# The local layers of an eight-core transformer kernel, cut into two streams of 256 tokens

## The chip, the cores and the metric

The kernel runs on all eight cores of one Trainium2 chip. Each core works on one sequence of 512 tokens with 128 features; the cores share nothing but the weights in memory. The metric is the device time of the slowest core in microseconds, as a median of several executions. A core has five engines with a queue each: TensorE (PE, matrix products into PSUM), VectorE (DVE), ScalarE (ACT), GpSimd (POOL) and SyncE (SP, which issues DMAs here). Each works through its own list of instructions in the order written, and semaphores tie the lists together.

## The reference

The whole computation is four blocks on an input of (8, 512, 128): an attention, a relative-position attention with a mixture of experts, a state-space block, and two layers of local attention with a gated feed-forward. Only the last block is touched:

```
def _layer(x, wqkv, qs, ksc, wo, lg, lb, w1, b1, w2, b2):
    h = shift_token(x)
    q, k, v = split(h @ wqkv)
    q, k = rotary_xpos(l2norm(q) * qs, l2norm(k) * ksc)
    o = local_attention(q, k, v)
    x = x + o @ wo
    h = shift_token(x)
    h = (h - mean(h)) / sqrt(var(h) + 1e-05) * lg + lb
    a, g = split(h @ w1 + b1)
    return x + (a * gelu(g)) @ w2 + b2
for l in range(2):
    x = _layer(x, ...)
x = layernorm(x_before + x)
```

`shift_token` takes half of the features from the token before; there are 8 heads of 64; a window of 64 tokens attends to itself and the window before; `a` and `g` have 341 columns each.

## The kernel before

`phase_local` holds one list per engine, written out by hand, in which features lie on the 128 partitions and tokens along the row. For each of the two layers it does three things over all 512 tokens.

The projections: the input is split into a high and a low half-precision part (`hx_parts`; ACT makes the low 64 features at L2004, DVE the shifted upper 64 at L2094 and the rests at L2096 and L2099). Eight projections (`PROJECTIONS`: four groups of two heads, queries and keys) each take six products of 512 columns on PE (L1772), a plain half and a rotated half in two PSUM banks. ACT squares the plain half (L1968), DVE multiplies both halves with the rotary tables and the scale vector (`turn_halves`, L2053 and L2056), and POOL adds them (L1739). Sums of squares go through PE (`key_norms`, L1789; `query_norms`, L1795), DVE (L2063, L2111) and ACT (`key_inverse`, L1974 and L1976; `query_inverse`, L1980 and L1982); POOL multiplies the keys with the inverse (L1745). Two pairs of banks hold projections, so a projection waits until the one two before it is read. Four value products (L1807) go to ACT (`copy_v`, L1986), and SP copies parts of the values to a shifted place by DMA (L1712, L1714).

The units: eight units per layer, each of 128 tokens and four heads (`UNIT_ORDER`: all token groups of the first four heads, then of the others). Per unit PE makes mask and scores (L1820, L1828), DVE the maximum (L2068, L2074), ACT four exponentials (L1997), DVE the inverse of the sums (L2079), POOL scales the probabilities (L1730), PE turns them (L1843), DVE copies them (L2083), PE weighs the values (L1860), and DVE copies the output (L2089). PE's list runs scores two units ahead. Banks: two score pairs, two for turned probabilities, two for outputs.

The rest: output projection in two halves (L1871), the residual sum (L2140), the shifted input of the norm (L2024 on ACT, L2144 on DVE), small products that shift the biases (L1878), the norm over the features (centre L1887, square L120, variance L1890, Ln L123, Exp L125, scale L2153), then three chunks of hidden columns (up L1896 and L1897, GELU L2030, gate L2158, down L1902) and the sum L2166. ACT loads the GELU table ahead and the other one after (L2026, L2032). Behind layer 1 stands a last norm (L111, L114, L2170) and the store.

All of one step stands ahead of all of the next in every list, as in PE's:

```
for u in range(UNITS - 1):
    if u + 2 < UNITS:
        scores(u + 2)
    turn(u)
    if u:
        weigh(u - 1)
turn(UNITS - 1)
weigh(UNITS - 2)
project_out(0)
weigh(UNITS - 1)
project_out(1)
shift_biases()
normalise()
```

## Time and profile before

| | us |
|---|---|
| median of 3 runs | 417.45 (416.36 to 418.09) |
| profiled execution, device time | 416.94 |
| its span on the slowest core (first to last instruction) | 415.2 |
| spans of the eight cores | 410.2 to 415.2 |
| busy in the span: PE / DVE / ACT / POOL | 360.6 / 257.0 / 221.1 / 147.0 |

The page and all rows are of the slowest core in that one execution. Busy time of PE is modelled from pipelined products and does not mean that it works at its peak; its granted clock is given as a share of 2.4 GHz, and the two levels seen are 1.0 and 0.5 (1.2 GHz). A product in f32 stands in the rows as two records. The chain of waits is followed back from the last instruction, at each step to what released it. The local layers begin at 276 us.

### The profile page before, as it was taken

What the parts mean: (1) busy time and instruction counts of PE and PEld (TensorE: products, weight loads), DVE (VectorE), ACT (ScalarE), POOL (GpSimd) and SP (SyncE); (2) the same over time, 40 slices, a digit from 0 to 9 for tenths busy, and PEclk for the clock granted to TensorE, in tenths of its full rate; (3) what the DMA queues carried; (4) which work ended last, traced back from release to release, by engine and by line L of the source; (5) the groups of instructions that cost most, each with busy time, mean ns of one, the idle gap of its engine ahead of it and who ended that gap; (6) DMA issues with size and microseconds to landing.
All of it is one profiled execution on the core that took longest, in us unless ns stands there. A gap on an engine that the chain in (4) does not pass through costs nothing. (4 is left out here: it accounts for less than half of the span.)

```text
span 415.2 us, 5814 instructions; the slowest of 8 cores (410.2 to 415.2 us)
## 1 busy us (share of the span) xinstructions
PE 360.6 (87%) x2060; PEld 172.8 (42%) x2060; DVE 257.0 (62%) x477; ACT 221.1 (53%) x477; POOL 147.0 (35%) x149
## 2 busy tenths in 40 slices
PE   3987798999999997889995999959977897979885
PEld 2653232343342323434442465723455632346641
DVE  0389777786566333768862799647657326757532
ACT  2461144463564764678973465323787342596254
POOL 4028343463200000058972181115755002854210
PEclk9999899999999999999999889778989988987999
DMA  6635980000000001970000000000120000120000
GB/s 181 163 105 154 326 229 2 1 2 0 2 0 2 1 2 30 298 283 2 0 2 2 0 0 0 2 0 2 34 57 2 2 0 0 25 66 2 2 0 25
DMA packets 8125, 20.81 MB, mean 50 GB/s; under 512 B 1392, under 2 KB 4976, under 8 KB 7316
## 3 DMA queue, kind: packets, MB, share of 16 engines
q1 hardware_dynamic: 8096, 20.44, 17.1%
q8 instruction: 16, 0.26, 0.3%
q14 instruction: 13, 0.11, 0.1%
HBM read 16.37 MB, written 2.88 MB: 46 GB/s over the span
## 5 line engine op out<-in xcount | busy, mean ns | idle before, releaser
L749 ACT ACTIVATE probs<-psum 128x512 f32<-128x512 f32 x64 | 37.8, 597 | 42.6 <-PE psum L576 36.8
L839 DVE TENSOR_REDUCE max_wide<-psum 128x1 f32<-128x512 f32 x64 | 41.0, 685 | 15.0 <-PE psum L559 14.6
L990 POOL TENSOR_TENSOR hidden_parts<-hidden_gated,hidden_parts 128x512 f16<-128x512 f32 x28 | 34.3, 1246 | 24.0 <-ACT hidden_parts L1062 24.0
L1997 ACT ACTIVATE l_probs<-psum,l_negmax,l_rq 128x128 f32<-128x128 f32 x64 | 28.5, 457 | 9.3 <-DVE l_negmax L2074 5.8
L467 POOL TENSOR_TENSOR rot<-turned_halves 128x512 f32<-128x512 f32 x16 | 20.4, 1292 | 35.8 <-DVE turned_halves L831 35.8
L1140 DVE TENSOR_TENSOR hidden_gated<-hidden,psum 128x512 f32<-128x512 f32 x32 | 21.2, 682 | 8.0 <-PE psum L1009 3.9
L1730 POOL TENSOR_TENSOR l_probs<-l_probs,l_prob_inverse 128x256 f32<-128x256 f32 x32 | 19.1, 613 | 19.5 <-DVE l_prob_inverse L2079 19.5
L574 PE MATMUL psum<-rot_hi,angle_hi 128*128 128x512 f16 x64 | 24.6, 385 | 0.8 <-ACT probs L749 0.7
L473 POOL TENSOR_TENSOR rot_lo<-rot,rot_hi 128x512 f16<-128x512 f32 x16 | 18.3, 1151 | 19.4 <-ACT rot_hi L742 19.4
L576 PE MATMUL psum<-rot_hi,angle_lo 128*128 128x512 f16 x64 | 24.3, 379 | 0.0
L575 PE MATMUL psum<-rot_lo,angle_hi 128*128 128x512 f16 x64 | 24.3, 379 | 0.0
L549 PE MATMUL psum<-angle_hi,rot_hi 128*128 128x512 f16 x64 | 20.1, 389 | 4.1 <-ACT rot_hi L742 2.9
L1739 POOL TENSOR_TENSOR keys<-l_halves 128x512 f32<-128x512 f32 x8 | 10.2, 1277 | 36.7 <-DVE l_halves L2056 36.6
L1062 ACT ACTIVATE hidden_parts<-hidden_gated 128x512 f16<-128x512 f32 x32 | 19.6, 626 | 6.3 <-DVE hidden_gated L1140 6.1
L1055 ACT ACTIVATE hidden<-psum 128x512 f32<-128x512 f32 x32 | 18.7, 590 | 2.9 <-PE psum L999 2.2
L742 ACT ACTIVATE rot_hi<-rot 128x512 f16<-128x512 f32 x16 | 10.0, 625 | 18.9 <-POOL rot L467 18.8
L984 POOL MEMSET gate_run_on<- 128x128 f32 x1 | 0.2, 205 | 54.2 <-POOLq L150 54.2
L1772 PE MATMUL psum<-l_hx_parts,l_split 128*128 128x512 f16 x48 | 13.8, 441 | 4.8 <-DVE l_hx_parts L2094 4.0
L2053 DVE SCALAR_TENSOR_TENSOR l_halves<-psum,l_weights,l_consts 128x512 f32<-128x512 f32 x16 | 12.0, 748 | 9.1 <-PE psum L1772 8.8
L120 ACT ACTIVATE norm_sq<-psum 128x256 f32<-128x256 f32 x14 | 5.4, 386 | 21.8 <-PE psum L111 20.1
L1843 PE MATMUL psum<-consts,l_probs 128*128 128x128 f32 x64 | 11.9, 314 | 5.9 <-POOL l_probs L1730 5.9
L618 PE MATMUL psum<-probs,v_aug 128*32 128x512 f32 x128 | 16.8, 604 | 0.0
(331 smaller groups left out, 870.7 us busy)
## 6 DMA issues: line engine op xcount, KB each, us to landing
l_weights<-in_l_weights SPq DMA_DIRECT2D x2, 2075.5 KB, 18.8
keys<-in_keys SPq DMA_DIRECT2D x1, 2048.0 KB, 11.2
values<-in_values SPq DMA_DIRECT2D x1, 2048.0 KB, 18.8
values<-values SPq DMA_DIRECT2D x14, 128.0 KB, 2.3
l_consts<-in_l_consts SPq DMA_DIRECT2D x1, 1104.0 KB, 9.3
ss_weights<-in_ss_weights SPq DMA_DIRECT2D x1, 812.0 KB
q_slots<-values SPq DMA_DIRECT2D x6, 128.0 KB, 2.2
k_slots<-values SPq DMA_DIRECT2D x6, 128.0 KB, 2.5
```

Source lines behind the costliest of these rows:

```text
L467: nc.gpsimd.tensor_tensor(rot[:, r], half[:, r // 2, r % 2, 0], half[:, r // 2, r % 2, 1], ALU.add).then_inc(rot_ready, 1)
L549: nc.tensor.matmul(rough_banks(u, k)[rr], rot_hi[u % 3][:, 2 * pair + rr, q_tile], angle_hi[:], start=True, stop=False)
L574: nc.tensor.matmul(ps, angle_hi[:, keys], rot_hi[t % 3][:, r], start=start, stop=False)
L575: nc.tensor.matmul(ps, angle_hi[:, keys], rot_lo[t % 3][:, r], start=False, stop=False)
L576: return nc.tensor.matmul(ps, angle_lo[:, keys], rot_hi[t % 3][:, r], start=False, stop=not start)
L749: nc.scalar.activation(probs[(4 * t + j) % 3][:, 2 * pair + rr], score_ps[rr], ACT.Exp, scale=SCALE).then_inc(exped, 1)
L839: nc.vector.tensor_reduce(max_wide[:, k, pair, rr, 8:9], rough_banks(u, k)[rr], AX_X, ALU.max).then_inc(maxed, 1)
L990: nc.gpsimd.tensor_tensor(hg_parts[x % (BEHIND + 1)][:, 1], hg[x % BEHIND][:], hg_parts[x % (BEHIND + 1)][:, 0], ALU.subtract).then_inc(po ...
L1062: nc.scalar.activation(hg_parts[x % (BEHIND + 1)][:, 0], hg[x % BEHIND][:], ACT.Copy).then_inc(high_ready, 1)
L1140: nc.vector.tensor_tensor(hg[x % BEHIND][:], h[x % (AHEAD + 2)][:], g_ps[x % 2], ALU.mult).then_inc(gated, 1)
L1730: nc.gpsimd.tensor_tensor(part, part, prec[u % 2][:, 2 * n:2 * n + 2].unsqueeze(2).to_broadcast([P, 2, P]), ALU.mult).then_inc(p_normed, 1)
L1997: last = nc.scalar.activation(probs[u % 2][:, slot], score[u % 2][n][:, P * e:P * e + P], ACT.Exp, bias=negmax[u % 2][:, slot:slot + 1], s ...
```

## The change

Each layer is worked as two streams of 256 tokens (`s = 2 * l + half`). The projections of a stream take 256 columns, with plain and rotated half in one bank (three banks in turn), so that `turn_halves` is one instruction against tables that ACT has scaled beforehand (`scale`, run at the end of the state-space phase). The order of the units is changed so that the first four cover the first 256 tokens with all heads. The output projection, norm and feed-forward of the first half stand among units 5 to 7, those of the second half of layer 0 among the projections of layer 1's first half; the last norm is done per half. `project_all` is called for one stream and then for the next. Turned probabilities have one bank, outputs two halves of one bank. The low rows of the norm's input move from ACT to POOL. The first product of a layer's scores waits for all value copies of both halves. The diff, cut to its core:

```
                 decays(2)
                 decays(3)
+                c.local_consts.scale(act, c.local)
                 c.norm.scalar(act, NORM_SS)
...
+    def scale(self, act, local):
+        for w in local:
+            for q in range(2):
+                for half in range(2):
+                    n = 2 * q + half
+                    nc.scalar.activation(self.scaled_tables[:, w.l, q, :, half], self.tables[:, n].rearrange("p (h t) -> p h t", h=2), ACT.Copy,
+                                         scale=w.vec[:, n:n + 1])
...
-UNIT_ORDER = tuple((j, hg) for hg in range(2) for j in range(NT))
+UNIT_ORDER = tuple((2 * p + j, hg) for p in range(2) for hg in range(2) for j in range(2))
...
-        turned_ps, bias_bank, o_ps = bank[4:6], bank[5], bank[6:8]
+        proj_banks = (bank[4], bank[5], bank[2])
+        turned_ps, o_ps = bank[4], halves_of(bank[5])
+        out_ps, cent_ps, var_ps, bias_ps = bank[6][:, 0:H], bank[6][:, H:T], bank[7][:, 0:H], bank[7][:, H:T]
...
             @block.tensor
             def _(pe):
+                def project(s, i):
+                    if i == 0:
+                        pe.wait_ge(hx_low, s + 1)
+                        pe.wait_ge(hx_high, s + 1)
+                        pe.wait_ge(hx_rest, 2 * s + 2)
...
+                    if k >= len(proj_banks):
+                        pe.wait_ge(halves, k - len(proj_banks) + 1)
...
+                def query_norms(s):
+                    pe.wait_ge(squared, N_PROJ * s + at_of(0, NT - 1) + 1)
+                    pe.wait_ge(v_copied, 2 * s + 1)
...
+                def scores(l, u):
+                    if u == 0:
+                        pe.wait_ge(v_copied, 4 * l + 4)
...
+                def project_all(s):
+                    for i in range(4):
+                        project(s, i)
+                    key_norms(s, 0)
+                    project(s, 4)
+                    key_norms(s, 1)
+                    project(s, 5)
+                    project(s, 6)
+                    values(s, 0)
+                    project(s, 7)
+                    query_norms(s)
+                    key_norms(s, 2)
+                    key_norms(s, 3)
+                    values(s, 1)
+                    turn_query_norms(s)
...
+                    for u in range(UNITS):
+                        if u + 2 < UNITS:
+                            scores(l, u + 2)
+                        if u == 5:
+                            project_out(s)
+                            shift_biases(l)
+                        if u == 6:
+                            centre(s)
+                        if u == 7:
+                            up_chunk(s, 0)
+                            up_chunk(s, 1)
+                        turn(l, u)
+                        if u:
+                            weigh(l, u - 1)
+                        if u == 6:
+                            variance(s)
+                        if u == 7:
+                            up_chunk(s, 2)
+                    weigh(l, UNITS - 1)
+                    project_out(s + 1)
+                    down_chunk(s, 0)
+                    down_chunk(s, 1)
+                    down_chunk(s, 2)
+                    centre(s + 1)
+                    variance(s + 1)
+                    if l + 1 < DEPTH:
+                        project(s + 2, 0)
...
+                        up_chunk(s + 1, 0)
+                        up_chunk(s + 1, 1)
+                        project(s + 2, 4)
...
+                        project_all(s + 3)
+                    else:
+                        centre(LAST)
+                        variance(LAST)
+                        up_chunk(s + 1, 0)
...
+                        down_chunk(s + 1, 2)
+                        centre(LAST + 1)
+                        variance(LAST + 1)
             @block.scalar
             def _(act):
+                def project_all(s):
+                    low_rows(s)
+                    for i in range(6):
+                        square(s, i)
+                    key_inverse(s, 0)
+                    square(s, 6)
+                    copy_v(s, 0)
+                    square(s, 7)
+                    query_inverse(s)
+                    copy_v(s, 1)
+                    key_inverse(s, 1)
...
+                    exps(l, 6, range(1))
+                    square_centred(s)
+                    exps(l, 6, range(1, 2))
+                    exps(l, 7, range(1))
+                    invert_deviation(s)
+                    exps(l, 7, range(1, 2))
                     nc.scalar.preload_act_table_set(GELU)
+                    for ch in range(CHUNKS):
+                        gelus(s, ch)
                     nc.scalar.preload_act_table_set(LN_EXP)
+                    square_centred(s + 1)
+                    if l + 1 < DEPTH:
+                        low_rows(s + 2)
+                        invert_deviation(s + 1)
+                        for i in range(4):
+                            square(s + 2, i)
+                        nc.scalar.preload_act_table_set(GELU)
...
             @block.vector
             def _(dve):
+                def turn_halves(s, i):
+                    dve.wait_ge(squared, k + 1)
+                    nc.vector.tensor_tensor(th[k % TH][:].rearrange("p n t -> p (n t)"), proj_banks[k % 3], consts.scaled(s, q), ALU.mult).then_inc(halves, 1)
...
+                def project_all(s):
+                    shift_rows(s)
+                    for i in range(6):
+                        turn_halves(s, i)
+                    read_key_norms(s, 0)
+                    turn_halves(s, 6)
+                    turn_halves(s, 7)
+                    read_query_norms(s)
+                    read_key_norms(s, 1)
+                    copy_rq(s)
...
+                    attend(s)
+                    maxima(l, 7)
+                    copy_probs(l, 5)
+                    copy_o(l, 4)
+                    add_shifts(l)
+                    invert(l, 6)
+                    copy_probs(l, 6)
+                    copy_o(l, 5)
+                    scale_centred(s)
+                    invert(l, 7)
+                    copy_probs(l, 7)
+                    copy_o(l, 6)
+                    copy_o(l, 7)
+                    gate(s, 0)
+                    gate(s, 1)
+                    gate(s, 2)
+                    attend(s + 1)
+                    feed(s)
```

## Rows read from the trace of the kernel before

**Rows 1.** The page, part 1: busy us, share of the span, instructions.
```profile
PE 360.6 (87%) x2060; PEld 172.8 (42%) x2060; DVE 257.0 (62%) x477; ACT 221.1 (53%) x477; POOL 147.0 (35%) x149
```

**Rows 2.** The chain that ended last, in order of time: start, us, what; stage boundaries.
```profile
277.61 4.44 PE psum L1772 x10
...
298.53 0.22 PE psum L1820 x2
...
321.54 0.66 PE psum L1843 x4
...
344.22 3.94 PE psum L1772 x10
...
364.64 0.22 PE psum L1820 x2
...
388.65 0.66 PE psum L1843 x4
...
412.10 0.42 DVE resid L2170
```

**Rows 3.** The same chain: pieces inside the stages.
```profile
300.32 0.04 ACT l_probs L1997
...
322.81 1.92 PE psum L1871 x8
...
327.27 1.09 PE psum L1878 x12
...
349.76 2.79 PE psum L1772 x12
...
382.93 1.89 ACT l_probs L1997 x8
...
388.60 0.04 issue
...
389.30 0.61 PE psum L1860 x16
...
401.51 0.86 PE psum L1896 x2
```

**Rows 4.** Groups of instructions by shape, 268 to 416 us; last the timeline's 272.03.
```profile
L1730 POOL TENSOR_TENSOR l_probs<-l_probs,l_prob_inverse 128x256 f32<-128x256 f32 x32 | 19.1, 613 | 19.5 <-DVE l_prob_inverse L2079 19.5
...
L2089 DVE TENSOR_SCALAR key_parts<-psum 128x256 f32<-128x256 f32 x16 | 6.7, 420 | 0.8 <-PE psum L1860 0.7
...
L1974 ACT ACTIVATE l_rinv<-l_ss_k 128x512 f32<-128x512 f32 x8 | 5.0, 623 | 0.0
...
L1986 ACT ACTIVATE values<-psum 128x512 f32<-128x512 f32 x8 | 4.5, 583 | 0.0
...
L123 ACT ACTIVATE norm_rstd<-psum,eps 128x256 f32<-128x256 f32 x8 | 3.7, 467 | 1.4 <-PE psum L114 0.7 <-PE psum L1890 0.7
...
L125 ACT ACTIVATE norm_rstd<-norm_rstd 128x256 f32<-128x256 f32 x8 | 3.3, 417 | 0.3
...
L2026 ACT ACT_TABLE_LOAD x2 | 2.6, 1283 | 0.0
...
L2153 DVE SCALAR_TENSOR_TENSOR normed<-psum,l_weights,norm_rstd 128x256 f32<-128x256 f32 x4 | 1.9, 484 | 5.6 <-ACT norm_rstd L125 5.6
...
L1552 DVE TENSOR_TENSOR key_parts<-key_parts,psum 128x512 f32<-128x512 f32 x1 | 0.7, 687 | 2.4 <-PE psum L1316 2.4
...
272.03 0.82 ACT L120 ACTIVATE norm_sq<-psum 128x256 f32<-128x256 f32 x2 [8.19 <-PE psum L111]
```

**Rows 5.** Windows of core 0: us, busy (count) per engine, PEclk, DMA share, GB/s.
```profile
270.00:277.60 7.60, 3.04 (x10) 1.29 (x9) 2.97 (x8) 3.08 (x7) 1.08 (x2) 0.88 0.00 0
277.60:282.00 4.40, 4.39 (x11) 1.63 (x12) 1.27 (x2) 0.00 (x0) 0.00 (x0) 0.50 0.00 0
...
302.00:306.70 4.70, 2.56 (x40) 1.53 (x40) 2.70 (x9) 4.67 (x18) 3.58 (x5) 0.98 0.36 80
306.70:309.70 3.00, 3.00 (x36) 2.10 (x36) 2.11 (x6) 2.44 (x12) 1.19 (x2) 0.50 0.02 5
```

More of the change, by code:

```diff
@@ new lines, in turn @@
+                def turn(l, u):
+                    at = UNITS * l + u
+                    pe.wait_ge(p_normed, 2 * at + 2)
+                    if u == 0:
+                        pe.wait_ge(halves, 2 * N_PROJ * (l + 1))
+                    if at:
+                        pe.wait_ge(p_copied, at)
+                    for slot in range(4):
+                        last = nc.tensor.transpose(turned_ps[:, P * slot:P * slot + P], probs[u % 2][:, slot], c.ident)
+                    last.then_inc(p_turned, 1)
@@ new lines, in project_out, with shift_biases @@
+                def project_out(s):
+                    pe.wait_ge(o_copied, NT * s + NT)
+                    for m in range(NT):
+                        last = nc.tensor.matmul(out_ps, c.local[s // 2].o[:, m], ot[:, m, cols_of(s)], start=(m == 0), stop=(m == NT - 1))
+                    last.then_inc(projected_out, 1)
+                def shift_biases(l):
+                    w = c.local[l]
+                    for k in range(2):
+                        for ch, (at, rows) in enumerate(HC):
+                            last = nc.tensor.matmul(bias_ps[0:rows, len(HC) * k + ch:len(HC) * k + ch + 1],
+                                                    w.w1[:, HID * k + at:HID * k + at + rows], w.vec[:, 5:6], start=True, stop=True)
+                    last.then_inc(shifts, 1)
@@ new lines, in down_chunk @@
+                def down_chunk(s, ch):
+                    rows = HC[ch][1]
+                    pe.wait_ge(gated, CHUNKS * s + ch + 1)
+                    last = nc.tensor.matmul(down_ps[s % 2], c.local[s // 2].w2[0:rows, ch], hid[ch][0:rows, cols_of(s)], start=(ch == 0), stop=(ch == CHUNKS - 1))
+                    if ch == CHUNKS - 1:
+                        last.then_inc(down, 1)
+                def project_all(s):
[13 more added lines that the diff above has]
+                    turn_query_norms(s)
@@ L2033, in _, with low_rows, square @@
-                norm.scalar(act, NORM_LAST)
+                def low_rows(s):
+                    if s >= 2:
+                        act.wait_ge(fed, s - 1)
+                    nc.scalar.activation(hx_parts[0:LD, 0, cols_of(s)], c.resid[0:LD, cols_of(s)], ACT.Copy, scale=HX_SCALE).then_inc(hx_low, 1)
+                def square(s, i):
+                    q, mm = PROJECTIONS[i]
+                    k = N_PROJ * s + i
+                    act.wait_ge(projected, k + 1)
+                    if q and NT * s + mm >= 2:
+                        act.wait_ge(k_ss, NT * s + mm - 1)
+                    nc.scalar.activation(sq_k[mm % 2][:] if q else sq_q[mm][:, cols_of(s)], proj_banks[k % 3][:, 0:H], ACT.Square).then_inc(squared, 1)
@@ new lines, in square_centred, with invert_deviation @@
+                def square_centred(s):
+                    act.wait_ge(centred, s + 1)
+                    nc.scalar.activation(norm.sq[s % 2], norm_banks(s)[0], ACT.Square).then_inc(cent_squared, 1)
+                def invert_deviation(s):
+                    act.wait_ge(var_ready, s + 1)
+                    nc.scalar.activation(norm.rstd[s % 2], norm_banks(s)[1], ACT.Ln, bias=c.eps[:]).then_inc(var_log, 1)
+                    act.wait_ge(var_log, s + 1)
+                    nc.scalar.activation(norm.rstd[s % 2], norm.rstd[s % 2], ACT.Exp, scale=-0.5).then_inc(inverse, 1)
@@ new lines, in feed @@
+                def feed(s):
+                    p, last = s % 2, s >= LAST - 2
+                    if last:
+                        dve.wait_ge(carried, p + 1)
+                    dve.wait_ge(down, s + 1)
+                    nc.vector.scalar_tensor_tensor(out=(y if last else resid)[p], in0=down_ps[p], scalar=c.local[s // 2].vec[:, 12:13],
+                                                   in1=(outer if last else resid)[p], op0=ALU.add, op1=ALU.add).then_inc(last_ready if last else fed, 1)
```

787 lines of the change are left out of this document (401 added, 386 removed).

## The prediction

> **What bounds the kernel now.** I read the page's busy shares first, then the chain of waits in order of time from 277 us on, then durations by shape, then the windows for TensorE's clock. TensorE (PE) is busy for 87% of the span, DVE 62%, ACT 53%, GpSimd (POOL) 35% [rows 1]. So no engine is full, and what matters is which stage waits for whom. The chain [rows 2] cuts each local layer in three. Layer 0: projections from 277.61 (first product) to 298.53 (first scores), 20.9 us; units from there to 321.54 (turning the probabilities of unit 7), 23.0; output projection, norm and feed-forward to 344.22, where layer 1's first product starts, 22.7. Layer 1: 20.4 (to 364.64), 24.0 (to 388.65), and 23.9 to the end of the last DVE step at 412.52. In the first stage the chain runs mostly on PE (L1772, twelve products of 512 columns in 2.79 us [rows 3]). In the third it is a serial chain through all engines with nothing beside it. The change puts most of that third stage beside other work, and pays by running the projections twice at half width, one half behind the other.
>
> All this is made against the profiled execution, 416.94 us (span 415.2), which is 0.5 us below the median of 417.45; the difference is inside what three runs spread.
>
> **Part 1, a stream's projections.** In the changed order PE, ACT and DVE each keep their queue in program order, and `project_all(s+1)` stands behind all of `project_all(s)`. PE's first product of the second half waits for `hx_low` and `hx_rest`. `hx_low` comes from `low_rows(s+1)`, which ACT issues behind the last `key_inverse` of the first half. So the halves do not overlap, and a stream costs its whole chain:
> PE, six projections and two key norms: a projection is six products of 256 columns, half of the row's 512, 0.11 us each, 0.66. (Twice as many weight loads per column: PEld's mean is 172.8 / 2060 = 0.08 us [rows 1], shorter than the product that hides it; were none hidden, 36 x 0.08 = 2.9 more.) A key norm in f32 is half of 0.86, 0.43 [rows 3]; 6 x 0.66 + 2 x 0.43 = 4.8.
> Then, from [rows 4]: ACT square of i=5, 0.41 (two take 0.82); DVE `turn_halves` 0.69 (L1552, one tensor-tensor of 512 from PSUM); DVE `read_key_norms`, also 512 from PSUM, 0.69; ACT `key_inverse(0)`, two of 0.62, 1.25; square of 6, value copy 0.58, square of 7, 1.4 in all, since these stand behind `key_inverse(0)`; DVE `turn_halves` 7, 0.69; `read_query_norms` 0.42; ACT Ln and Exp of 256, 0.47 + 0.42; value copy 0.58; `key_inverse(1)` 1.25; `low_rows` 0.42 (nearest: the Exp of 256); DVE's third shift step 0.48. That is 9.2. Fifteen handoffs of about 0.05 (the chain's "issue" row [rows 3]) add 0.75. **One stream takes 14.7 us.** The second ends for us at the value copy, on which the first scores wait: 4.8 + 7.0 + 0.65 = 12.5.
> Layer 0: 14.7 + 12.5, plus a cold start. PE was granted 1.2 GHz (0.50) from 277.6 to 282.0, after 7.6 us in which it worked 3.0 [rows 5]; 4.4 us at half rate cost 2.2, and before pays it too. The first half-width product also waits for all three shift steps: 0.6 later (two of 0.42 to 0.48 more, less what the halved first one saves). Together 30.0 against 20.9: **+9.1**.
> Layer 1: its first stream carries feed-forward work of the other half: two table loads of 1.28 and three GELUs (by the 0.47 row) are 4.0 us on ACT. Bounds: nothing if it all fills waits, 4.0 if none does; I take 2.2, the middle, as ACT waits in this stretch for PE as well. 14.7 + 2.2 + 12.5 = 29.4 against 20.4: **+9.0**.
>
> **Part 2, the units.** Exps start 1.8 us after the first scores (298.53 to 300.32 [rows 2, 3]), and I keep that. A unit costs at least 1.89 us (ACT's eight exp records [rows 3]) and in the mean 2.65 ((23.0 - 1.8) / 8, clock falls in it). I take 2.1, near the lower end, and charge the clock apart: 1.8 + 6 x 2.1 = 14.4. Then the order couples the engines: behind `square_centred(0)` in ACT's queue stand the second half of exps 6 and all of exps 7, and its product on PE waits for the output projection. In turn: rest of a maximum 0.5, copy of probabilities 0.69 and of outputs 0.42, 1.6; PE 1.92 (projection, L1871), 1.09 (bias shifts, L1878), turn 0.66, weigh 0.61, centre 0.43 = 4.7; square 0.41, half the exps 0.95, POOL 0.61, turn 0.66, weigh 0.61, variance 0.43 = 3.7; Ln, Exp, scale 0.47 + 0.42 + 0.48; two up chunks 4 x 0.43 = 1.7; handoffs 0.6 [rows 3, 4]. Sum 28.1: **+5.1** in layer 0, **+4.1** in layer 1.
>
> **Part 3, what is left behind the units.** Layer 0: turn 0.66, weigh 0.61, up 0.86, weigh 0.61, copy 0.42, output projection 1.92, three down products 1.3, feed 0.48, `low_rows` 0.42, shift 0.48, handoffs 0.5: 8.3 against 22.7, **-14.4**. Layer 1 has nothing to run beside its last half: the same up to the down products 6.4; centre, square, variance, Ln, Exp 2.2; the first half's last norm 1.7, which ACT does first; table load 1.28; GELU, gate, down, up, GELU, gate, down, feed 4.1; last norm 2.6; about thirty handoffs 1.5: 19.7 against 23.9, **-4.2**.
>
> **Edits at nothing.** The eight table scalings go on ACT ahead of the state-space norm, at 0.62 each 5.0 us, and lie in ACT's 8.19 us of waiting before 272.03 [rows 4]; were it not idle there, up to 5.0. They make `turn_halves` one instruction, counted above. `turned_ps` in one bank makes a turn wait for the copy of the unit before, and `weigh` for the previous output copy: POOL's two scalings of 0.61 per unit cover the first, the turn (0.66) the 0.42 of the second. Low rows move from ACT to POOL, and the residual copy is done in halves there (below 0.7 each); POOL works a third of the span. SP issues the same value DMAs in the same order, each behind its value copy; the unit that needs the last comes four units, 8 us, later.
>
> **Sum at full clock**: layer 0 9.1 + 5.1 - 14.4 = -0.2; layer 1 9.0 + 4.1 - 4.2 = +8.9; +8.7 in all.
>
> **The clock.** PE worked 2.56 of 4.70 us in 302.0:306.7 and then had 1.2 GHz for 3 us; 3.04 of 7.60 ahead of the fall at 277.6 [rows 5]. In the second half of each stream PE has some 2.5 us of work (two key norms 0.86, three value products 0.7, query norms and their turn about 1) in a chain of 9 us, so I charge the streams at s=1 and s=3 a cold start each, 2 x 2.2 = 4.4. Bounds: 0 and 4.4. Falls inside the units, as now, cost 0 to some 3; I take 2. So +15.1: 416.9 + 15.1 = **432.0 us**.
> The Trainium skill, TensorE: Matmul & The Clock Gate, HAM oscillation, says that a PE which idles between bursts starts each burst slow again, and advises an order that keeps it warm. The rows agree in kind; the rule speaks against this change and by it the price is that of the third rival below.
>
> **Rivals.**
> *Clock stays up* (0.20): nothing of the 6.4 is paid. For: the up product at 401.51 runs at full rate (0.86 for 512 columns [rows 3]) though it stands behind the norm's chain through ACT and DVE. Against: the fall at 306.7 came in a stretch busier than these [rows 5]. Time 416.9 + 8.7 = 425.6.
> *Streams overlap, faster* (0.12): if a stream's chain were 10.2 us, half of what the stage takes now, 18.1 of Parts 1 go and the sum is -9.4 + clock 2: 409.5. For: DVE and ACT are far from full [rows 1], and a queue in order hurts only where its head waits. Against: the chain above is forced by the order written. It decides below 12.5 us per stream (8.7 / 4 off 14.7). The Trainium skill, Perfetto Trace Analysis, Optimization Strategy, holds that interleaving regimes with different limits can pay; here that is the -14.4 of layer 0, which the rows show, and it stands beside 18.1 lost.
> *Clock falls more often* (0.15): also in units 6 and 7, where PE waits twice for other engines, and in the tail: half rate over the 4.7 + 3 us there twice, and 2 more behind: +7, 439 us.
> *The overlap is worth less or more by small amounts* (0.08): a stream at 12.5 to 13, with no cold start: 417 to 420.
> *Forecast* (0.45): 432.
> That the change doesn't do what it says holds for the last half: its feed-forward runs alone, as Part 3 counts it.
>
> **Numbers.** 432.0. Range 419 to 441: below it lie the overlap case, above it more than the third rival. A measurement of this kernel tells 0.5%, about 2 us, from no change. Faster by more: 0.12. Within: 0.06. Slower: 0.82.
>
> **What would show it.** In the profile after: 14 to 17 us from a stream's first L1772-like product to the next stream's, with PE idle before it; about 28 us from first scores to the turn of unit 7; some 8 us from there to layer 1's first product; exps 6 split, with ACT idle between; clock 0.5 at the start of s=1 and s=3. A second stream whose projections start before the first one's key norms are done would prove Part 1 wrong, and with it the sign.

## The result and the profile after

The kernel before took 417.62 us (median of 4 executions, 416.36 to 418.09), the changed one 444.25 (median of 4, 440.78 to 489.42; the comparison leaves disturbed executions out). The ratio is **1.059** (95% interval 1.054 to 1.064): the change costs 24.6 us. The profiled execution after took 440.78 us, its span is 439.0 on core 4, against 416.94 and 415.2. The page's busy shares after:

```profile
PE 366.6 (84%) x2224; PEld 195.4 (45%) x2224; DVE 261.3 (60%) x493; ACT 234.8 (53%) x513; POOL 152.8 (35%) x171
```

Beside [rows 1], PE, DVE and ACT work 6.0, 4.3 and 13.7 us more, and the span is 23.8 longer: most of the loss is waiting, or PE at half rate. (5.0 of ACT's 13.7 are the eight table scalings; they begin at 263.74, and ACT still waits 3.31 us behind them, so they cost nothing.) The chain of waits after, in order of time (start, us, what; L1813 is the projections' product, L1882 a unit's first score product, L1904 the turn, L1839 key norms, L2090 and L2092 Ln and Exp of the key norms, L2075 the low rows, L2208 the third shift step; later kernels have the same lines moved by a few):

```profile
278.01 4.84 PE psum L1813 x24
...
290.17 2.01 PE psum L1839 x4
...
293.68 0.53 ACT l_rinv L2090
...
294.23 0.63 ACT l_rinv L2092
...
294.86 0.31 ACT l_hx_parts L2075
...
295.19 1.29 DVE l_hx_parts L2208
...
296.73 5.28 PE psum L1813 x24
...
302.01 0.85 PE psum L1839 x2
...
313.20 0.38 PE psum L1882 x2
...
345.26 0.85 PE psum L1904 x4
...
354.70 2.95 PE psum L1813 x24
...
372.61 2.94 PE psum L1813 x24
...
385.04 0.38 PE psum L1882 x2
...
415.40 0.44 PE psum L1904 x4
...
435.94 0.42 DVE resid L2310
```

This is cut as [rows 2] were. The first stream's first product stands at 278.01, the second's at 296.73, first scores at 313.20, the turn of unit 7 at 345.26, then layer 1: 354.70, 372.61, 385.04, 415.40, and the end at 436.36. Between 293.68 and 296.73 the reader sees the second stream held back: ACT's Ln and Exp, its low rows behind them, then DVE's shift step of 1.29, and PE starts with 24 products in 5.28, where layer 1's second stream took 2.94 for the same 24 (372.61). From one stream's first product to the next one's it is 18.7 us in layer 0 and 17.9 in layer 1, where 14 to 17 had been expected.

From the timeline (start, us; in brackets the idle time before and what ended it), POOL's key multiplication beside that shift step, and two places in the units of layer 0:

```profile
294.94 1.26 POOL L1771 TENSOR_TENSOR keys<-l_k_sum,l_rinv 128x512 f32<-128x512 f32 x1 [4.02 <-ACT l_rinv L2092]
...
329.65 1.99 PE L1932 MATMUL psum<-key_parts,l_weights 128*128 128x256 f32 x8
...
331.49 1.25 PE L1940 MATMUL psum<-l_weights 128*128 128x1 f32 x12
...
334.51 0.38 ACT L2121 ACTIVATE norm_sq<-psum 128x256 f32<-128x256 f32 x1 [4.94 <-PE psum L1954]
...
336.72 1.02 PE L1904 MATMUL psum<-consts,l_probs 128*128 128x128 f32 x4 [2.25 <-POOL l_probs L1755]
```

PE's output projection (1.99) and bias shifts (1.25) stand ahead of unit 5's turn, and ACT waits 4.94 us for the centred product with its exps of unit 6 half done, as the prediction said. Then PE waits 2.25, and from 336.72 its products take close to twice their time. The windows of core 4 (columns as in [rows 5]) show where else:

```profile
288.00:292.00 4.00, 2.91 (x13) 1.59 (x14) 1.81 (x3) 2.06 (x6) 2.65 (x3) 0.64 0.30 66
296.70:302.00 5.30, 5.27 (x25) 3.78 (x26) 2.07 (x3) 1.15 (x3) 1.45 (x2) 0.50 0.01 2
309.00:312.50 3.50, 3.50 (x17) 1.88 (x9) 1.65 (x3) 0.98 (x3) 1.49 (x3) 0.58 0.34 75
336.70:347.00 10.30, 8.75 (x50) 6.41 (x50) 2.53 (x6) 4.00 (x9) 1.19 (x2) 0.51 0.00 0
348.00:361.00 13.00, 11.66 (x81) 8.97 (x81) 8.13 (x18) 7.54 (x15) 3.34 (x5) 1.00 0.01 1
408.50:412.30 3.80, 3.32 (x22) 2.15 (x22) 1.12 (x2) 0.39 (x1) 0.00 (x0) 0.55 0.00 0
```

In layer 0 the clock was 0.50 to 0.58 at the second stream's start and in the second half of that stream, 0.64 around the first one's query norms, and 0.51 for 10.3 us in units 6 and 7. In layer 1 it stayed at 1.00 until unit 6, where 408.5 to 412.3 shows 0.55.

Stages of all kernels, in us, from the same boundaries of each one's chain (core with the longest span). The forecast's clock terms are put at the second streams' start (2.2 each) and the units (1 each); its 0.6 for a later first product stands ahead of these stages, where 0.4 was measured:

| kernel | projections 0 | units 0 | behind 0 | projections 1 | units 1 | tail | sum |
|---|---|---|---|---|---|---|---|
| before | 20.9 | 23.0 | 22.7 | 20.4 | 24.0 | 23.9 | 134.9 |
| forecast | 31.6 | 29.1 | 8.3 | 31.6 | 29.1 | 19.7 | 149.4 |
| changed | 35.2 | 32.1 | 9.4 | 30.3 | 30.4 | 21.0 | 158.4 |
| rows first | 28.0 | 31.9 | 9.6 | 34.4 | 29.8 | 21.0 | 154.5 |
| keys late | 30.4 | 31.4 | 9.1 | 31.1 | 31.4 | 21.5 | 154.9 |
| feed-forward behind | 32.7 | 21.9 | 19.9 | 33.4 | 21.9 | 32.2 | 162.0 |
| extra products | 29.6 | 29.5 | 8.6 | 33.5 | 29.5 | 21.0 | 151.7 |
| overlap | 23.1 | 32.4 | 8.6 | 26.8 | 31.4 | 21.5 | 143.8 |
| loosened units | 33.2 | 26.5 | 11.4 | 30.3 | 26.4 | 23.8 | 151.7 |
| plain first stream | 35.2 | 32.1 | 18.5 | 34.8 | 30.3 | 21.0 | 171.9 |
| before, extra products | 18.8 | 21.6 | 21.0 | 18.8 | 21.6 | 23.9 | 125.6 |
| all | 20.6 | 24.5 | 11.4 | 25.9 | 26.7 | 24.4 | 133.5 |
| before, biases moved | 18.8 | 22.1 | 20.3 | 18.8 | 22.1 | 23.2 | 125.2 |

Each line is one core, the slowest of its profile, and the cores of one execution differ by where the clock fell. The changed kernel's eight, cut in the same way:

| core | projections 0 | units 0 | behind 0 | projections 1 | units 1 | tail | sum |
|---|---|---|---|---|---|---|---|
| 4 and 1 | 35.2 | 32.0 to 32.1 | 9.4 to 9.5 | 30.3 | 30.4 | 21.0 | 158.4 |
| 3 | 34.8 | 30.3 | 8.6 | 33.4 | 29.7 | 21.0 | 157.7 |
| 0, 2, 5, 6, 7 | 32.0 to 32.9 | 29.8 | 8.6 | 33.3 to 33.4 | 29.7 to 29.8 | 20.9 to 21.0 | 154.4 to 155.3 |

On cores 4 and 1, and for a shorter time on 3, the clock fell in units 6 and 7 of layer 0. On the five others it fell early in the units and stood at 1.00 later, as in two windows of core 0:

```profile
319.00:322.50 3.50, 3.30 (x30) 2.04 (x31) 2.62 (x10) 2.46 (x13) 1.25 (x3) 0.61 0.01 2
...
337.00:347.00 10.00, 6.97 (x72) 5.20 (x73) 3.86 (x11) 6.32 (x16) 1.80 (x3) 1.00 0.00 0
```

So a difference of up to 4 us between two lines of the large table can be such a difference of cores. Where that changes a reading, the other cores are given.

### The profile page after: what moved, and what is told of

Read it like the earlier page. It is cut to its first block and busy times, and to the rows that moved or that the text cites. A ratio compares the mean times of both kernels' runs of the same rounds, so it can differ in the third digit from the quotient of the medians.

```text
span 439.0 us, 6310 instructions; the slowest of 8 cores (431.8 to 439.0 us)
## 1 busy us (share of the span) xinstructions
PE 366.6 (84%) x2224; PEld 195.4 (45%) x2224; DVE 261.3 (60%) x493; ACT 234.8 (53%) x513; POOL 152.8 (35%) x171
## 5 line engine op out<-in xcount | busy, mean ns | idle before, releaser
L2221 DVE TENSOR_TENSOR l_halves<-psum,l_scaled_tables 128x512 f32<-128x512 f32 x32 | 21.9, 691 | 18.9 <-ACT l_sq_q L2083 9.8
L467 POOL TENSOR_TENSOR rot<-turned_halves 128x512 f32<-128x512 f32 x16 | 20.4, 1295 | 34.9 <-DVE turned_halves L831 34.9
L1755 POOL TENSOR_TENSOR l_probs<-l_probs,l_prob_inverse 128x256 f32<-128x256 f32 x32 | 19.1, 614 | 29.2 <-DVE l_prob_inverse L2255 29.2
L574 PE MATMUL psum<-rot_hi,angle_hi 128*128 128x512 f16 x64 | 24.6, 385 | 0.8 <-ACT probs L749 0.7
L549 PE MATMUL psum<-angle_hi,rot_hi 128*128 128x512 f16 x64 | 19.7, 381 | 4.1 <-ACT rot_hi L742 2.9
L1813 PE MATMUL psum<-l_hx_parts,l_split 128*128 128x256 f16 x96 | 16.4, 339 | 7.8 <-DVE l_hx_parts L2208 7.8
L1055 ACT ACTIVATE hidden<-psum 128x512 f32<-128x512 f32 x32 | 18.7, 590 | 2.9 <-PE psum L999 2.2
L1764 POOL TENSOR_TENSOR keys<-l_halves 128x256 f32<-128x256 f32 x16 | 11.5, 727 | 18.7 <-DVE l_halves L2221 18.7
L1813 PEld LDWEIGHTS psum<-l_hx_parts,l_split 128*128 128x128 f16 x96 | 11.5, 121 | 12.8 <-issue 8.7
L1771 POOL TENSOR_TENSOR keys<-l_k_sum,l_rinv 128x512 f32<-128x512 f32 x8 | 10.2, 1270 | 19.0 <-ACT l_rinv L2092 19.0
## 6 DMA issues: line engine op xcount, KB each, us to landing
values<-in_values SPq DMA_DIRECT2D x1, 2048.0 KB, 18.8
```

What stands on the lines that cost most here:

```text
L467: nc.gpsimd.tensor_tensor(rot[:, r], half[:, r // 2, r % 2, 0], half[:, r // 2, r % 2, 1], ALU.add).then_inc(rot_ready, 1)
L574: nc.tensor.matmul(ps, angle_hi[:, keys], rot_hi[t % 3][:, r], start=start, stop=False)
L1755: nc.gpsimd.tensor_tensor(part, part, prec[u % 2][:, 2 * n:2 * n + 2].unsqueeze(2).to_broadcast([P, 2, P]), ALU.mult).then_inc(p_normed, 1)
L1813: last = nc.tensor.matmul(to, of[:, int(n == 1)], by[:, int(n == 2)], start=(n == 0), stop=(n == 2))
L2221: nc.vector.tensor_tensor(th[k % TH][:].rearrange("p n t -> p (n t)"), proj_banks[k % 3], consts.scaled(s, q), ALU.mult).then_inc(halves, 1)
```

## The experiments

Times are ratios to the kernel before, timed on the same chip; against the changed kernel, the difference of the two ratios times 417 us is given. The intervals reach 0.2 to 1.0% to either side, so what an edit did is read from the stages above. Projections 1 must be read with one thing in mind: the second stream of layer 1 starts after a wait of 3.4 to 3.5 us in the kernels whose streams run one behind the other (4.2 with the keys late), and on some cores at 2.4 GHz, on others at 1.2. In the changed kernel itself core 4 and core 1 took 2.94 and 2.95 for the 24 products, the six other cores 4.2 to 4.4, as core 2 in its timeline:

```profile
367.57 4.23 PE L1813 MATMUL psum<-l_hx_parts,l_weights 128*128 128x256 f16 x24 [3.47 <-DVE l_hx_parts L2208]
```

**Rows first.** In layer 0, ACT and DVE prepare the second half's rows behind the first's.
```diff
 ACT  low_rows(0)
+ACT  low_rows(1)
 DVE  shift_rows(0)
+DVE  shift_rows(1)
```


> Edit: in layer 0 the second half's low rows and shift steps are issued right behind the first half's, at the start of the phase; nothing else moves. In the changed kernel PE waits 3.47 us between the two streams of layer 0 and its first 24 products there run at half rate. Theory (a queue in order holds the second stream back, and the wait brings a cold clock): no wait of 3.5 us before the second stream, its first products at the granted clock 1.00, the third shift step back from 1.28 to about 0.5 because it no longer lies beside POOL's key multiplication; ACT still ends the first stream's second key_inverse before it squares for the second one, so the stage of projections in layer 0 goes from 35.2 to 30 or 31, and the time falls by 4 to 5 us. Rival (the wait only moves, from PE's start to ACT's queue): PE starts early and then waits for the squares; 1 to 2 us fall. Layer 1 unchanged in both.


Ratio 1.046 (1.038 to 1.053), 5.5 us below the changed kernel: the theory's, a little above its 4 to 5. Projections 0 fell by 7.2, to 28.0 where 30 or 31 was expected; on the eight cores they were 32.0 to 35.2 and are 27.9 to 30.3. Projections 1 show 4.1 more, as this profile's core began the second stream there at half rate (5.28). The third shift step, by the timeline of DVE, layer 0's second stream and layer 1's:

```profile
276.74 0.42 DVE L2211 SCALAR_TENSOR_TENSOR l_hx_parts<-resid,l_hx_parts 64x256 f16<-64x256 f32 x1
...
361.87 1.28 DVE L2211 SCALAR_TENSOR_TENSOR l_hx_parts<-resid,l_hx_parts 64x256 f16<-64x256 f32 x1 [0.94 <-ACT l_hx_parts L2075]
```

The same step takes 0.42 alone and 1.28 where it begins beside POOL's key multiplication.

**Keys late.** The first pair of key norms' Ln and Exp goes behind the query norms'.
```diff
-key_inverse(s, 0); square(s, 6); copy_v(s, 0); square(s, 7); query_inverse(s)
+square(s, 6); copy_v(s, 0); square(s, 7); query_inverse(s); key_inverse(s, 0)
```


> Edit: in all four streams ACT does its Ln and Exp for the first pair of key norms (1.25 us) behind square 7 and the query norms' Ln and Exp, not ahead of square 6; POOL's first key multiplication moves behind its last add. Theory (the chain of a stream goes through this pair because ACT's queue is in order): ACT has the pair done while it waits for PE's value product, each stream is 1.0 to 1.3 shorter, the time falls by 4 to 5 us (2 per layer). Rival (PE's second half of the stream or DVE's key-norm read holds the same length anyway): under 1 us in all.


Ratio 1.045 (1.038 to 1.052): 5.7 less, in time a little above the theory's 4 to 5. But the stages say it fell in layer 0 (35.2 to 30.4, two streams of 16.5 and 14.0), not 2 per layer, and 2.9 of these 4.8 are clock: the second halves of both streams, at half rate in the changed kernel, stood at 1.00 here (windows 288 to 292 and 305 to 309.7). With the slow starts taken out as well, both streams of layer 0 and the second of layer 1 are 0.9 to 1.0 shorter than at full clock in the other runs, as the theory has it. Layer 1's first stream stayed (18.1 against 17.9), so this pair does not set its length; that the feed-forward pieces do is the nearest explanation. Its second one paid a cold start (4.26 for the 24 products), which core 4 of the changed kernel did not, so that its line for layer 1 shows nothing of the gain.

**Feed-forward behind.** The streams stay, the first half's feed-forward part stands behind unit 7.
```diff
-    if u == 5: project_out(s); shift_biases(l)
-    if u == 6: centre(s) ... variance(s)
-    if u == 7: up_chunk(s, 0); up_chunk(s, 1) ... up_chunk(s, 2)
+weigh(l, 7); project_out(s); shift_biases(l); centre(s); variance(s); up_chunk(s, 0 to 2)
```


> Edit: the streams stay; the first half's output projection, bias shifts, norm and up products come behind the last unit instead of between units 5, 6 and 7, and exps 6 and 7 are no longer split. Theory (the interleave couples the engines in the units, but what it takes out behind them is worth more): first scores to the last turn falls from 32.1 and 30.4 to 23 or 24 each; behind the units some 9 to 10 us come in series in each layer; time up by 2 to 5 us. Rival (the interleave loses as it stands, since half of it runs at the low clock): time falls by 2 us or more. If the units stay at 27 or more without any interleave, neither holds and the one-bank turn or the new order of units is what costs.


Ratio 1.065 (1.057 to 1.073): 2.4 more, the theory's. The two intervals overlap, but the sums of all eight cores, 161.2 to 162.1, lie above all of the changed kernel's. Turn of unit 7 and layer 1's first product in its chain (first scores were at 312.13):

```profile
334.07 0.67 PE psum L1903 x4
...
353.98 2.94 PE psum L1812 x24
```

Units of 21.9 are below those of before (23.0, and 21.6 at full clock, see below), so the one bank for the turns and the new order of units cost little; PE waits for the one bank's copy once a layer, 0.96 us. On core 4 the interleave takes 10.5 and 11.2 us out behind the units, and puts 10.2 and 8.5 into them: in layer 0 it is worth 0.3 us. That is with core 4's clock. Units 0 and the stretch behind them are 41.8 together here and 41.5 on core 4 of the changed kernel, but 38.4 on the five cores whose clock did not fall in units 6 and 7: there the interleave is worth 3.4.

**Extra products.** PE multiplies into a bank that nobody reads, where it waits.
```diff
+warm(14)   # ahead of query_norms, s = 0 and 1
+warm(27)   # ahead of project(1, 0)
+warm(16)   # unit 6, behind centre(s)
+warm(8)    # unit 7, ahead of up_chunk(s, 0)
```


> Edit: PE gets extra products of 128x256 bf16 into a bank that nobody reads: 14 ahead of the query norms in both streams of layer 0, 27 ahead of the second stream's first product there, 16 behind the centring in unit 6 and 8 ahead of the up products in unit 7 of both layers. They stand where PE waits now. Theory (what was missed in the forecast is the clock in layer 0): the granted clock stays at 1.00 in these stretches; projections of layer 0 from 35.2 to about 30 (1.7 in the first stream's second half, 2.3 at the second one's start, 1.3 in its second half), units of layer 0 from 32.1 to about 28, of layer 1 from 30.4 to about 29.5; the time falls by 8 to 10 us. Rival (the chain there goes through ACT and DVE, and PE's rate is hidden): the clock rises and the time falls by 3 us or less. Rival (extra products only delay): time up.


Ratio 1.041 (1.035 to 1.047): 7.6 less, just under the theory's 8 to 10. Chain, and windows (clock behind the five busy times):

```profile
278.07 4.90 PE psum L1813 x24
...
289.86 1.06 PE psum L1839 x4
...
295.26 2.94 PE psum L1813 x24
...
305.09 1.06 PE psum L1839 x4
...
307.68 0.38 PE psum L1882 x2
...
337.17 0.44 PE psum L1904 x4
```

```profile
287.00:291.00 4.00, 3.42 (x29) 2.30 (x28) 1.76 (x4) 2.73 (x7) 2.81 (x4) 1.00 0.17 38
313.00:316.50 3.50, 3.50 (x28) 2.13 (x30) 2.55 (x9) 2.50 (x12) 1.19 (x2) 0.52 0.01 2
328.00:338.00 10.00, 9.11 (x94) 6.71 (x93) 3.84 (x14) 6.14 (x18) 2.41 (x4) 1.00 0.01 2
```

The first stream's key norms take 1.06 instead of 2.01, the second stream's products 2.94 instead of 5.28, its key norms 1.06. Projections 0 fell by 5.6, as expected. **At full clock the second stream takes 12.4 us.** Units 0 fell by 2.6 only, to 29.5. They run at 1.00 in units 6 and 7, but the clock now fell early in them (0.52 over 313 to 316.5; in layer 1 0.68 over 383 to 388), which the changed kernel's core 4 did not pay. The two kernels show what full clock gives: from the first scores to unit 5's turn 19.5 us in the changed kernel (20.1 here), from there to unit 7's turn 9.4 here (12.5 in the changed kernel). Together 28.9, still far above before's: the clock is not all of their excess. The five cores of the changed kernel that kept the clock in units 6 and 7 take 9.4 there without any extra product.

**Overlap.** The streams overlap in every queue; in layer 0 with the rows first, in both with the keys late.
```diff
-project_all(0); project_all(1)
+project(0, 0..7); project(1, 0); query_norms(0); project(1, 1); key_norms(0, 2..3)
+values(0, 1); project(1, 2); turn_query_norms(0); project(1, 3); key_norms(1, 0) ...
```


> Edit: the two streams of a layer overlap in every queue. Layer 0: rows of both halves first; the second stream's first four projections, squares and turned halves stand between the query norms, key norms and value product of the first. Layer 1: its second stream starts behind the first one's last key norm. Key inverses stand behind the squares as in the run with late keys. Theory (the forecast's step: a stream costs its whole chain because the queues run one half behind the other): PE has 9.3 us of work per stream at full clock, so the projections of layer 0 go from 35.2 to 22 to 25 with the cold start that before has as well, layer 1 from 30.3 to 26 or 27; units and what stands behind them as they were; time down by 13 to 16 us, to 428 to 431. Rival (DVE, ACT and POOL hold the streams at 7 to 8 us of work each plus their waits, and half-width pieces simply cost more): layer 0 still at 28 or more, time down by 8 or less.


Ratio 1.029 (1.021 to 1.037), 12.6 below the changed kernel:

```profile
276.92 4.45 PE psum L1816 x24
...
300.05 0.38 PE psum L1885 x2
...
340.98 2.94 PE psum L1816 x24
...
367.81 0.38 PE psum L1885 x2
```

Projections 0 are 23.1 (22 to 25 expected; 2.2 above before's), projections 1 26.8 (26 or 27 expected). In time it is 12.6, just under the 13 to 16 that stood, by the stages 14.6: the theory's, and far from the rival's 8 or less. The edit holds rows first and late keys as well, so what the overlap alone is worth is not separated: rows first alone came to 28.0.

**Loosened units.** The output projection, centring and variance stand behind the turns of units 5, 6 and 7, bias shifts at unit 0, scale and up products behind unit 7; exps are whole.
```diff
-u == 5: project_out, shift_biases, turn(5), weigh(4)
+u == 0: shift_biases ... u == 5: turn(5), weigh(4), project_out
-exps(6, half); square_centred(s); exps(6, half); exps(7, half); invert_deviation(s); exps(7, half)
+exps(6); exps(7); square_centred(s); invert_deviation(s)
```


> Edit: the streams stay; in the units the bias shifts stand at unit 0, the output projection behind unit 5's turn, the centring behind unit 6's, the variance behind unit 7's; ACT does exps 6 and 7 whole and squares the centred half behind them; scale and up products come behind the last unit. So nothing of the feed-forward part stands ahead of a unit's own steps, and part of it still runs beside them. Theory (the order couples the engines: ACT waits 4.94 us for the centred product while exps of 6 and 7 are ready): units from 32.1 and 30.4 to 24 to 26; behind them 9.4 to about 14, the tail 21.0 to about 25; time down by 3 to 6 us. Rival (it is a plain sum: what leaves the units comes back behind them, as with the feed-forward part wholly behind, where units fell by 10 and the rest rose by 10): time within 2 us of the changed kernel.


Ratio 1.049 (1.042 to 1.055): 4.2 less.

```profile
312.33 0.38 PE psum L1882 x2
...
338.84 0.66 PE psum L1904 x4
...
350.28 2.94 PE psum L1813 x24
```

On core 4's lines units fall by 5.6 and 4.0, and behind them come back 2.0 and 2.8. But the net 3.6 of layer 0 is mostly clock: units 0 and the stretch behind them are 37.9 to 38.0 on all eight cores here, against 41.5 on cores 4 and 1 of the changed kernel and 38.4 on five others; units 1 and tail are 50.2 to 50.3 against 51.3 and 50.7. Where the clock had not fallen in units 6 and 7, the new order is worth 0.4 a layer. So the time is the theory's, but the order by itself is nearer the rival's plain sum. What went is the half rate in units 6 and 7, on every core, and at the start of layer 1's second stream, which took 2.94 on all eight. That the order is what keeps the clock up there was not tested by itself.

**Plain first stream.** The second half's feed-forward chunks end before layer 1's first stream begins.
```diff
-project(2, 0..3); up_chunk(1, 0); up_chunk(1, 1); project(2, 4) ... down_chunk(1, 2) ...
+up_chunk(1, 0..2) and down_chunk(1, 0..2); project_all(2)
```


> Edit: in layer 0 the second half's feed-forward chunks run to their end before layer 1's first stream begins; that stream then is like the first one of layer 0. Theory (forecast: GELUs and two table loads lengthen the first stream of layer 1 by 2.2, bounds 0 and 4.0, and what they take out behind the units is worth 7 to 8): layer 1's projections from 30.3 to 27 or 28, the stretch from the last turn to layer 1's first product from 9.4 to 16 or 17; time up by 4 to 5 us. Rival (the interleave of feed-forward and projections is not worth it either): no change or faster.


Ratio 1.082 (1.073 to 1.092): 9.7 more, twice the theory's. What stands behind the units rose by 9.1 where 7 was expected, and projections 1 did not fall on the slowest core: both streams start at half rate there (4.45 and 5.28 for 24 products). On cores 3, 6 and 7, where the first one kept the full clock (2.94), projections 1 were 29.2 and that stream 15.2. So without the feed-forward pieces the first stream is 2.7 shorter, inside the theory's bounds, and on the slowest core half rate takes that back. The interleave there is worth more than forecast; that it helps by keeping PE at work is likely, and not shown by itself.

**Before, extra products.** The kernel before, nothing moved.
```diff
+22 behind the state-space norm; 8 and 14 at the start of layers 0 and 1
+14 ahead of the up products; 6 ahead of turn(0); 7 ahead of scores(3)
```


> Edit, on the kernel before: PE gets extra products of 128x256 bf16 into a bank nobody reads, where it waits: 22 behind the state-space norm's variance, 8 and 14 at the start of layers 0 and 1, 14 ahead of the up products, 6 ahead of the first turn and 7 ahead of the fourth scores. Nothing else changes. Theory (the clock is a term of its own and the kernel before pays it too): the granted clock stays at 1.00 at 277.6, 334 and 344 and in units 1 to 4; 2.2 less at layer 0's start, 1.3 per layer in the up products where it fell, 1.4 at layer 1's start, 1 to 2 in each layer's units: 5 to 7 us faster than before, 410 to 412. Rival (PE's rate is hidden by other engines there, or the extra products come late and only delay): 2 us faster or less.


Ratio **0.983** (0.979 to 0.986): 7.2 us faster than the kernel before, a little more than the theory's 5 to 7. Its chain, and two windows, the first in the units where before fell to 0.50 [rows 5], the second in the up products (in this kernel L1779 is the projections' product, L1827 the scores, L1850 the turn):

```profile
279.39 2.33 PE psum L1779 x10
...
298.20 0.22 PE psum L1827 x2
...
319.77 0.66 PE psum L1850 x4
...
340.73 2.33 PE psum L1779 x10
...
359.54 0.22 PE psum L1827 x2
...
381.11 0.66 PE psum L1850 x4
...
404.55 0.42 DVE resid L2185
```

```profile
306.00:308.00 2.00, 2.00 (x44) 1.38 (x40) 1.54 (x6) 1.62 (x9) 0.68 (x2) 1.00 0.02 3
335.00:337.00 2.00, 2.00 (x6) 0.84 (x5) 0.18 (x2) 0.87 (x2) 0.00 (x0) 1.00 0.00 0
```

Every stage but the tail is 1.4 to 2.4 shorter. The sum falls by 9.3; layer 0 began 1.8 later in this profile. The sums of the eight cores were 132.5 to 134.9 and are 125.6 to 127.2; the three cores with 127.2 show the clock once more down, 0.79 over 313 to 321 us.

**All.** Overlap, loosened units and extra products in one; in a layer's last stream the value copy goes ahead of the key inverses.
```diff
+overlap, loosened units
+warm(22), warm(8)    # ahead of layer 0
+warm(16), warm(8)    # ahead of scores(2) and turn(0)
```


> Edit: the changed kernel with overlapping streams, loosened units and extra products on PE where it waits (22 behind the state-space norm's variance, 8 at layer 0's start, 16 ahead of the third scores, 8 ahead of the first turn); in a layer's last stream the value copy stands ahead of the first key inverse. Theory (the loss is the sum of three separable terms: streams one behind the other, coupled units, cold clock): projections of layer 0 about 20 (23.1 less the cold start 2.2 and 1.2 of key inverse), units 24, behind them 11.4, projections of layer 1 about 25.5, units 24, tail 23.8; 129 against 134.9 in the kernel before: 410 to 412. Rival (the terms share waits and don't add up): 416 or more, no better than the kernel before.


Ratio 0.998 (0.995 to 1.000): 416.3, where 410 to 412 was expected and 416 was the rival's bound. The terms nearly add up: projections 0, units 0, what lies behind them, projections 1 and the tail came within 0.6 of what was written, none below it. Of the 4.8 by which the sum exceeds the expected stages, 2.7 are the units of layer 1, where the clock fell in spite of the extra products:

```profile
368.00:380.00 12.00, 11.30 (x143) 7.66 (x141) 8.01 (x24) 7.37 (x32) 5.80 (x10) 0.72 0.01 1
```

At full clock the units took 24.5 in this kernel's layer 0, so 2.2 of the 26.7 are the fall. On the seven other cores the sums are 130.6 to 131.4. So the rival's bound was reached, and nearly half of the shortfall is a clock that I had taken as held; whether the rest are terms that share waits is not separated. The kernel before with extra products stays the fastest.

**Before, biases moved.** The kernel before with extra products, and the bias shifts in unit 1.
```diff
+if u == 1: shift_biases()    # in place of 7 extra products
-project_out(1); shift_biases()
+project_out(1)
```


> Edit: the kernel before with the extra products on PE of the earlier run, and with the bias shifts (twelve products, 1.09 us) moved from behind the output projection into unit 1, in place of the seven extra products there. Theory (what the change was after, work of the serial stretch beside the units, pays where it stands in PE's waits and ahead of nobody): the stretch behind the last turn shortens by about 1.1 in each layer, units as long as with the extra products; 407 against 409. Rival (PE's block delays the fourth scores, or DVE's two small adds delay the maxima): no gain or slower than 409.


Ratio 0.982 (0.979 to 0.985), the same as without: the rival's. The stretch behind shortened by 0.7 a layer, the units lengthened by 0.5.

## Why the prediction missed its size

The sign was right, and so was most of the mechanism. 440.8 stands against 432.0, just under the upper end of the range, while the median lies above that end. By the profiled executions 8.8 us were missed, by the stages of core 4 9.0 less 0.2 in the start. 4.3 of these 9.0 are clock beyond what was charged (3.2 in projections 0, 2.1 in units 0, 0.8 behind them, 0.4 in units 1, less 2.2 in projections 1); the rest is the chain, longer than its sums at full clock.

**Part 1** held as a chain: 12.5 was forecast for a second stream, and 12.4 measured wherever the clock was full (extra products in layer 0, core 4 in layer 1). A first stream is 17.2 with extra products, 2.0 of it cold start; so 15.2 against 14.7, and 0.8 of these 15.2 is the third shift step at 1.28 instead of the 0.48 of the sum. That the queues' order forces it was argued from the code; the overlap shows it: 35.2 became 23.1, the second stream's slow start included, in an edit that also moves rows and keys.

**The step that failed is the clock's.** "I charge the streams at s=1 and s=3 a cold start each, 2 x 2.2." In layer 0 the second stream's start cost 2.8 (24 products 2.3, two key norms 0.85 for 0.43). But the second halves of both streams ran at half rate as well: query norms, key norms and value product 1.08, 2.01 and 0.88 against 0.64, 1.06 and 0.66 in the first (1.6), key norms and value product 1.73 and 1.29 against 1.06 and 0.66 in the second (1.3). These 2.9 and the 0.6 at the start are 3.5 of the 3.6 missed in projections 0. I had written that PE works little in these 9 us, and charged it only for the start behind them. In layer 1 it went the other way on the slowest core, and that was luck: nothing was paid at the second stream's start (12.4 against 14.7), while the feed-forward pieces cost the first one 2.7 (17.9 against 15.2) where I took 2.2; together 1.3 less than forecast. The six other cores paid 3.0 more there.

**Part 2** took 2 us for the clock in both units together. On core 4 layer 0 alone lost more: 10.3 us at 0.51. At full clock the units are 28.9 to 29.0 in both layers (19.5 to unit 5's turn, 9.4 from there) against 28.1; so 0.9 a layer of the coupling was not counted, and 3.1 in layer 0 and 1.4 in layer 1 are clock. Both together are the 4.3 missed, 1 a layer having been charged.

**Part 3** was too hopeful by 1.1 in layer 0 and by 1.3 in the tail; 0.8 of the 1.1 is core 4's clock again, as the stretch is 8.6 on the six cores at full rate. More important is what I did not ask of it: it books -14.4 behind the units and +5.1 in them as separate things. The run with the feed-forward part behind shows that in layer 0 of core 4, with its clock, one pays for the other to within 0.3; on the five cores without that fall the difference is 3.4.

**The rivals.** *Clock falls more often* (0.15, 439 us) is what came on top of the forecast, in the units 6 and 7 that it names, on cores 4 and 1; in the tail, which it names too, the clock stayed at 1.00. Its 439 was nearer than the forecast's 432, and its condition, PE waiting twice in these units, stood in my own Part 2: it deserved more than 0.15. The Trainium skill, TensorE: Matmul & The Clock Gate, HAM oscillation, says that a PE which idles between bursts starts the next one slow. Core 4's rows of layer 0 agree (0.51 behind the waits of unit 6); the five cores at 1.00 in the same units do not. *Streams overlap* is refuted by the chain (the second stream's products start 6.6 us after the first one's last key norms begin). *The overlap is worth less or more by small amounts* asked for streams of 12.5 to 13 without a cold start; they were 18.7 and 17.9. *Clock stays up* fits layer 1's projections on cores 4 and 1 and units 6 and 7 on the five others, and nowhere the whole kernel.

The edits at nothing held nearly: units of 21.9 leave little room for a cost of the one bank (0.96 us of waiting a layer), and the table scalings lie in ACT's idle time.

What stays open: why two cores of eight kept the full clock over the same 3.5 us wait in layer 1, why the clock falls early in the units on some cores and late on others, and what the tail's 1.3 is.

## What to carry to other kernels

Splitting a stage into two streams needs queues that let the second one in before the first is through; one behind the other, each pays the whole chain of waits again. It is not enough by itself: with the overlap this kernel was still 2.9% slower than before. Work moved from a serial stretch into a pipelined one is a gain only in that one's idle time: ask what stands behind it in each queue, since the 10 to 11 us moved here came back as 8 to 10 us of waiting. A wait of TensorE costs twice where the clock falls with it; price the stretch behind it at both rates, and try idle products in the waits first, which here gave 1.7% with nothing moved. And look at every core before a stage is compared between two runs: in one execution the same stage differed by up to 3 us from core to core.

## What the runs showed of the hardware

The third shift step (DVE, 64x256, two inputs in SBUF) took 0.42 alone and 1.28 where it began beside POOL's key multiplication (1.26): at the second streams of both layers in the changed kernel, and of layer 1 alone in the one with rows first. The Trainium skill, SBUF — State Buffer, Who interferes with whom, says that a DVE instruction with two SBUF inputs contends with a GpSimd instruction that reads SBUF, and that the order of issue decides which of the two is blocked. The rows agree: POOL's multiplication ran from 294.94 to 296.20, and DVE's step, begun at 295.19, ended 0.27 us behind it.

Extra products of 128x256 bf16 in PE's waits kept the granted clock at 1.00 on the slowest core of the kernel before, where three other cores showed 0.79 over 313 to 321 us, and were worth 7.2 us there. In the kernel with all edits the same products held it in one layer's units and not in the other's, and not in the same one on every core: core 7 showed 0.72 over 368 to 380 in layer 1, core 0 0.51 over 303 to 306 in layer 0.

After the same wait of 3.46 to 3.50 us, ahead of the second stream of layer 1 in the changed kernel, two cores took 2.94 and 2.95 us for 24 products and six took 4.21 to 4.37.
